# Two tap sums on GpSimd, the low part of the sum of all taps ahead of the last tap's, and the first batch's messages in place of six warming matmuls

### Which function is being tuned?

```python
# x (32, 256, 128), adj (32, 256, 256); conv2_w (128, 128, 17)
h = relu(bn1(conv1d(xc, conv1_w)))                 # kernel width 1
h = bn2(conv1d(h, conv2_w, pad=8))                 # kernel width 17, the "taps"
x_conv = relu(h + xc)
s = x @ w_se.T + b_se
A = exp(-dist(s, s)) * adj
msg = relu(x @ w_msg.T + b_msg)
x_nmp = A @ msg
r, z, n = gates(x_conv, x_nmp, x)                  # a GRU cell
out = layernorm(x + (1 - z) * n + z * x)
```

### What does the change do?

GpSimd makes the sums of taps 0 and 2 and of taps 1 and 3, under a signal of their own that ScalarE waits on. VectorE no longer makes them; it signals the low part of the sum of all taps by itself, and the last tap's low part has another signal, for which TensorE waits ahead of the first product's fifth tap. The messages of batch 0 come straight behind the first chunk of the first convolution, and the six warming matmuls that stood there are gone.

```diff
-WARM = 10, 6
+WARM = 10
...
         # TensorE, the first product
+                elif first and n == 0:
+                    taps(n, range(TG), out)
+                    pe.wait_ge(last_tap_ready, 1)
+                    taps(n, range(TG, TG + 1), out).then_inc(conv2_done, 1)
...
         # TensorE, start
-            warm(side_bank[0], WARM[0], 4)
+            warm(side_bank[0], WARM, 4)
             pe.wait_ge(first_loaded, 16)
             conv1_first(0)
-            warm(shared_bank, WARM[1], 2)
+            pe.wait_ge(small_ready, 2)
+            messages(0, 0, True)
             for k in (1, 2, 3):
                 conv1_first(k)
-            pe.wait_ge(small_ready, 2)
-            for b in range(6):
+            for b in range(1, 6):
                 messages(0, b, True)
...
         # ScalarE
-            act.wait_ge(tapsum_ready, 2)
+            act.wait_ge(crosssum_ready, 1)
             sum_hi(1)
...
-            act.wait_ge(tapsum_ready, 3)
+            act.wait_ge(crosssum_ready, 2)
             sum_hi(2)
...
         # GpSimd
+            pool.wait_ge(taps_loaded, 32)
+            for i, a, b in ((1, 0, 2), (2, 1, 3)):
+                t = taps[:, :, :].rearrange("p (g k) o -> p g k o", k=4)
+                nc.gpsimd.tensor_tensor(tapsum[i], t[:, :, a, :], t[:, :, b, :], ALU.add).then_inc(crosssum_ready, 1)
...
         # VectorE
             TT(tapsum[4], tapsum[0], tapsum[3], ALU.add).then_inc(tapsum_ready, 1)
             for k in (1, 2, 3):
                 h3_lo(0, k)
-            setup_sum(1, 0, 2).then_inc(tapsum_ready, 1)
-            setup_sum_lo(4, 1)
-            setup_last_tap_lo(2).then_inc(cw_ready, 1)
+            setup_sum_lo(4, 1).then_inc(cw_ready, 1)
+            setup_last_tap_lo(2).then_inc(last_tap_ready, 1)
...
-            setup_sum(2, 1, 3).then_inc(tapsum_ready, 1)
             for k in (2, 3):
                 d_lo(0, k, True)
             setup_sum_lo(2, 5).then_inc(cw_ready, 1)
```

More of the change, by code:

```diff
@@ L181, in build @@
         first_loaded, gatesw_loaded = sem("first_loaded"), sem("gatesw_loaded")
-        warm_ready = sem("warm_ready")
+        warm_ready, last_tap_ready = sem("warm_ready"), sem("last_tap_ready")
+        crosssum_ready = sem("crosssum_ready")
         pconst_ready, eps_added, pool_step = sem("pconst_ready"), sem("eps_added"), sem("pool_step")
```

### What does the profiler show before the change?

The page is one execution under the profiler, slowest core; times in us unless marked ns, Lnnn a source line. Parts: engine busy times, 40 slices in busy tenths (PEclk is TensorE's granted clock), DMA queues, the critical chain, the costliest instruction groups (busy, mean ns, idle before and its releaser), DMA issues.

```text
span 288.0 us, 5026 instructions
## 1 busy us (share of the span) xinstructions
PE 280.0 (97%) x1502; PEld 234.4 (81%) x1502; DVE 249.1 (86%) x661; ACT 205.6 (71%) x472; POOL 57.8 (20%) x82
## 2 busy tenths in 40 slices
PE   8999999999999999999999999999999999999991
PEld 6787787888887889888888789988888788988881
DVE  2699999989999998759999999849999999836795
ACT  2897856698974849778885749868895776935363
POOL 2000006401203082002202155002200437000124
PEclk9999999999999999999999999999999999999998
DMA  7602450370103221562203040382211040260003
GB/s 243 241 0 74 149 201 18 108 250 31 52 38 113 73 73 45 160 237 73 73 36 109 9 137 36 124 277 73 73 36 36 0 146 1 109 182 0 33 6 109
DMA packets 12257, 27.24 MB, mean 95 GB/s; under 512 B 1362, under 2 KB 2132, under 8 KB 12116
## 3 DMA queue, kind: packets, MB, share of 16 engines
q1 hardware_dynamic: 11956, 26.03, 27.1%
q10 hardware_dynamic: 288, 1.05, 1.0%
HBM read 22.88 MB, written 4.19 MB: 94 GB/s over the span
## 4 chain that ended last, share of the span: by engine, by line
PE 92%; DVE 4%; issue 1%; ACT 1%; POOL 1%; POOLq 0%; DVEq 0%
PE bank L401 90%; PE bank L678 2%; DVE first L1448 1%; PE bank L455 1%; DVE xr L1662 0%; DVE xr L1667 0%; ACT hn L1022 0%; DVE first L1454 0%; POOL first L1108 0%; POOLq L89 0%; DVE xn L1461 0%; DVE hn L1476 0%; DVE hn L1653 0%; POOL first L1179 0%; ACT z L1017 0%
## 5 line engine op out<-in xcount | busy, mean ns | idle before, releaser
L401 PE MATMUL bank<-x_hi,w_hl 128*128 128x512 f32 (+1 forms) x122 | 44.6, 406 | 0.0
L401 PE MATMUL bank<-c_hi,w_hl 128*128 128x512 f32 (+1 forms) x98 | 35.2, 386 | 0.0
L1160 POOL TENSOR_TENSOR EF<-EF 128x198 f32<-128x198 f32 x12 | 7.9, 656 | 124.1 <-DVE EF L1337 124.1
L401 PE MATMUL bank<-T_hi,cw_hi 128*128 128x256 f32 (+1 forms) x87 | 29.0, 333 | 0.0
L401 PE MATMUL bank<-m_hi,w_hl 128*128 128x512 f32 (+1 forms) x74 | 27.0, 384 | 0.0
L401 PE MATMUL bank<-T_lo,cw_hi 128*128 128x256 f32 (+1 forms) x87 | 26.8, 308 | 0.0
L401 PEld LDWEIGHTS bank<-x_hi,w_hl 128*128 128x128 f32 x122 | 23.0, 188 | 4.6
L401 PE MATMUL bank<-T_hi,cw_lo 128*128 128x256 f32 (+1 forms) x87 | 26.7, 307 | 0.0
L401 PE MATMUL bank<-x_lo,w_hl 128*128 128x512 f32 (+1 forms) x61 | 23.9, 391 | 0.0
L1645 DVE SCALAR_TENSOR_TENSOR hn<-xr,hn 128x512 f32<-128x512 f32 x15 | 12.9, 861 | 12.3 <-ACT hn L1008 12.3
L401 PE MATMUL bank<-ec_hi,cw_hi 128*128 128x512 f32 x56 | 23.4, 417 | 0.1
(11 more groups left out here) (184 smaller groups left out, 834.7 us busy)
## 6 DMA issues: line engine op xcount, KB each, us to landing
adj<-adj_dram SPq DMA_DIRECT2D x16, 512.0 KB, 4.9
x<-xt_dram SPq DMA_DIRECT2D x16, 256.0 KB, 3.2
xn<-xn_dram SPq DMA_DIRECT2D x16, 256.0 KB, 4.8
out_dram<-xn SPq DMA_DIRECT2D x15, 256.0 KB, 2.1
xr<-xt_dram SPq DMA_DIRECT2D x12, 256.0 KB, 3.7
xn<-wcv_dram SPq DMA_DIRECT2D x1, 1024.0 KB, 7.4
xr<-xt_dram ACTq DMA_DIRECT2D x1, 768.0 KB, 5.9
EF<-wsm_dram SPq DMA_DIRECT2D x1, 512.0 KB, 3.2
```

The costliest lines, as they stand in the source:

```text
L401: return nc.tensor.matmul(out, lhs, rhs, start=start, stop=stop, skip_group_check=True)
L1160: nc.gpsimd.tensor_tensor(next_diff(k), even[:, :, 2:], odd[:, :, 0:HQ - 2], ALU.subtract).then_inc(odd_step, 1)
```

### What were the times without the change?

| what | before |
|---|---|
| time, median of 3 runs | 289.67 us (289.59 to 289.83) |
| the profiled execution | 289.80 us, its span 288.0 us |
| TensorE busy | 280.0 us (97%) |
| VectorE busy | 249.1 us (86%) |
| ScalarE busy | 205.6 us (71%) |
| GpSimd busy | 57.8 us (20%) |
| chain that ended last | TensorE 92%, VectorE 4%, issue 1%, ScalarE 1%, GpSimd 1% |

### Did it help?

The edit cost 0.55% of the run time.

| | before | after |
|---|---|---|
| time, median | 289.93 us (289.59 to 290.24, 8 runs) | 291.25 us (290.95 to 292.69, 8 runs) |
| profiled execution, its span | 289.80 us, 288.0 us | 291.25 us, 289.4 us |
| ratio, 95% interval | | 1.0055 (1.0036 to 1.0075) |

What follows compares the result with a forecast made beforehand. The prediction took the start of the second convolution's first product as the bound: slowed VectorE sums, less what the removed add pays back, start it some 1.1 us late, giving likeliest 290.7 us, range 289.2 to 291.4 us.

Steps and rivals of the forecast that it cites:

- TensorE hardly stops behind the first product, so a shift there reaches the end: After start-up, a shift of the second convolution's first product, at 13.93 us before, should reach the end nearly in full.
- The chain is landing, three sums, ScalarE's rounding and two message banks, a warming matmul: Ahead of the first product: VectorE's sums 9.72 to 11.74 us, ScalarE to 13.28, then one warming matmul and the low part.
- The six warming matmuls are not on it: At the start on TensorE: removing these 1.27 us (modelled) only makes TensorE wait longer for ScalarE.
- GpSimd's two adds take some 3.8 us, from 9.7 to 13.5 us: As the chain begins: estimated for two adds of 512 elements, from three adds of 256 that took 3.01 us.
- All three of VectorE's sums slow to 1.22 us, and end near 13.2 us, 1.5 us late: Beside GpSimd's adds, VectorE's sums slow like one product measured at 1.22 us, ending near 13.2 us instead of 11.74.
- The removed add pays back too little: VectorE loses one 0.69 us add ahead of the low part, but ScalarE's part of the chain doesn't pass through it.
- The gain of 0.4 us by itself: Taking the add from VectorE, without GpSimd's disturbance, would start the first product at about 13.55 us.
- First product 1.1 us late, 290.7 us: Slowed sums, 1.54 us of ScalarE and a warming matmul to about 15.05 us start it late; likeliest time 290.7 us.

### Why the direction was right and the size too small

The main cause of the loss is that GpSimd's two adds and VectorE's sums of taps, which stand on the chain to the second convolution's first product, take turns, so that a sum waits for an add to end. Each of the two adds cost VectorE one wait of about 1 us: two sums of 0.69 us became 1.77 and 1.65 us. With only the two sums moved to GpSimd the kernel took 291.48 us, ratio to before 1.0048 (1.0031 to 1.0065); with them back on VectorE and the rest of the change kept it took 289.66 us, ratio 0.9991 (0.9982 to 1.0001). The Trainium skill, "SBUF — State Buffer", section "Who interferes with whom", says that a VectorE instruction with two inputs in SBUF contends with a GpSimd instruction that reads SBUF, and not with one that only writes it. The traces agree: the sums took 1.77 and 1.65 us beside adds, and 0.68 and 0.69 us when GpSimd filled the same tiles at that time in place of adding, which only writes (289.52 us in one execution, with the two sums left out).

- **TensorE hardly stops behind the first product, so a shift there reaches the end.** Right. The first product came 1.64 us later in the span, the rest took 273.83 us against 274.07.
- **The chain is landing, three sums, ScalarE's rounding and two message banks, a warming matmul.** Right. ScalarE's part took 13.65 to 15.19 us, the 1.54 us that the prediction had, and the chain of waits shows these steps one behind the other.
- **The six warming matmuls are not on it.** Right. With only the first batch's messages put in their place the kernel took 289.84 us, ratio 1.0004 (0.9991 to 1.0017), and the first product came 4.21 us behind the first sum, as before.
- **GpSimd's two adds take some 3.8 us, from 9.7 to 13.5 us.** Near: 3.46 us, from 9.63 to 13.09.
- **All three of VectorE's sums slow to 1.22 us, and end near 13.2 us, 1.5 us late.** This is the step that failed: the term was too small, and it took the collision for a slower pace of every sum. The 1.22 us was read off one VectorE product beside GpSimd adds of 256 elements (0.74 to 1.06 us each). (Three sums at 1.22 us from 9.72 us would also end at about 13.3 and not 13.2 us.) Measured, a sum takes its own 0.69 us plus the rest of the add it waits for, and the two adds of 512 elements cost 1.07 and 0.96 us. The three sums took 13.65 - 9.59 = 4.06 us against 2.02 before: 2.04 us late. The same row allows the other reading: 1.22 - 0.69 = 0.53 us as one wait for one add of 256 elements makes some 1.06 us for an add of 512 and 2.1 us for two, an estimate made with the result in hand. With one sum alone on GpSimd a single sum of 1.77 us appeared, the others stayed at 0.69, and the kernel took 290.50 us, ratio 1.0036 (1.0008 to 1.0064).
- **The removed add pays back too little.** Right, in the changed kernel: from the end of the sum of all taps to the first product it took 15.57 - 13.65 = 1.92 us against 13.93 - 11.74 = 2.19, a gain of 0.27 us. Counted from the landing of the taps, 2.04 - 0.27 = 1.77 us is the loss. The gain of 0.4 us by itself did not appear: with GpSimd filling the tiles in place of adding, the first product came 4.20 us behind the first sum against 4.21. There VectorE had the sum of all taps at 11.69 us, but ScalarE was still busy with the first convolution and began its rounding at 12.01; why it was late there stays open, so this gain is neither shown nor excluded.
- **First product 1.1 us late, 290.7 us.** It was 1.64 us in the span, 1.77 from the landing, and the time 291.25 us. The half microsecond of difference is the term of the three sums, 2.04 us against 1.5. A second cost, which the prediction had no term for, may stand in some executions: six of the eight runs of the changed kernel took 290.95 to 291.40 us, two 292.61 and 292.69. Over these two TensorE's mean granted clock was 0.991 and 0.989, over the six 0.992 to 0.997. In the kernel with GpSimd's adds held back behind VectorE's three sums one such execution (292.79 us) was profiled, and in it TensorE's clock stood at half behind its idle time (below). No trace has a long execution of the changed kernel, so that the same happened there is likely and not shown.

### What carries over to other kernels?

Before giving work to an idle GpSimd, look at what VectorE does at that time: here an operation with two operands in SBUF waited for a GpSimd add, and the adds waited for it in turn (1.73 to 1.78 us recorded for one beside sums of 0.69 us, 1.33 and 1.41 beside operations of 0.3 us). So price a chain by one add per collision, sized by the length of that add (1.07 and 0.96 us here), and not by a share of VectorE's own time. Holding the adds back behind VectorE's three sums only moved the collisions to the next two-operand operations of the same chain (291.07 us). What lowers VectorE's load is worth nothing where the operations in front of it decide when TensorE can start.

### What did the runs show of the hardware that was not expected?

Whether a VectorE operation waited went by how many of its operands lay in SBUF, and the kernel before shows that too. It has GpSimd operations that read two tiles in SBUF from 50.73 to 53.61 us. Beside them VectorE's operations with both operands in SBUF took 1.18 and 1.26 us, and the one between them, which takes one operand from a bank that TensorE wrote (not SBUF), took 0.74 us, as it does at 39.34 us with GpSimd idle (0.75). The first of them took 0.68 us again at 54.08 us, when GpSimd was done.

```profile
50.73 2.88 POOL L1153 TENSOR_TENSOR tw_lo<-xn,tw_hi 128x256 fp32r<-128x256 f32 x3 [1.22 <-ACT tw_hi L1056]
...
51.13 1.18 DVE L1433 SCALAR_TENSOR_TENSOR c_lo<-H,c_hi 128x512 fp32r<-128x512 f32 x1
52.24 0.74 DVE L1427 SCALAR_TENSOR_TENSOR H<-bank,vec,H 128x512 f32<-128x512 f32 x1
52.90 1.26 DVE L1273 TENSOR_TENSOR x_lo<-x,x_hi 128x512 fp32r<-128x512 f32 x1
54.08 0.68 DVE L1433 SCALAR_TENSOR_TENSOR c_lo<-H,c_hi 128x512 fp32r<-128x512 f32 x1
```

The engines changed over at the ends of instructions, even where three VectorE operations stood back to back: with GpSimd's adds held back behind the three sums, the three low parts of the first convolution, 0.3 us each alone, took 1.79 us together, the longest 1.37 us by the view of that line, so one of them waited for a whole add.

In the profiled execution of that same kernel TensorE's granted clock stood at half, the lower of its two levels (1.2 of 2.4 GHz), behind an idle time of 1.44 us. The stretches before, at and after the first product (length us, then busy us and instructions of PE, PEld, DVE, ACT and POOL, PEclk, DMA share, GB/s; PEclk, the granted clock, is the third from the end):

```profile
13.50:15.46 1.96, 0.51 (x1) 0.22 (x2) 1.96 (x4) 0.63 (x1) 1.26 (x1) 1.00 0.00 0
15.46:16.50 1.04, 1.04 (x3) 0.85 (x4) 1.00 (x7) 0.53 (x2) 0.00 (x0) 0.52 0.00 0
16.50:17.50 1.00, 1.00 (x4) 0.81 (x3) 1.00 (x3) 1.00 (x6) 0.00 (x0) 0.50 0.00 0
17.50:18.50 1.00, 1.00 (x3) 0.76 (x3) 1.00 (x6) 0.72 (x3) 0.00 (x0) 0.50 0.00 0
18.50:19.50 1.00, 1.00 (x5) 0.78 (x4) 0.89 (x3) 0.73 (x2) 0.00 (x0) 0.79 0.00 0
19.50:20.50 1.00, 1.00 (x6) 0.82 (x5) 0.26 (x1) 0.00 (x0) 0.00 (x0) 1.00 0.00 0
```

In these records the matmuls of the first product followed each other at 0.43 us until 18.5 us, and at 0.23 us from 18.95 us on. The first eight took 18.95 - 15.46 = 3.49 us, where eight at 0.23 us take 1.84: some 1.65 us lost, an estimate, and about what sets this kernel's four long runs (292.67 to 293.42 us) off from its six short ones (290.83 to 291.11). In the changed kernel's profiled execution the clock stayed at 1.00 through an idle time of 1.67 us. So an idle gap ahead of a dense stretch was followed by a loss longer than the gap in one execution and by none in another; what decides between them stays open.
